# Moving the routing and the second norm of a fused attention and expert kernel to other slots of its schedule

**Trace summary.** How to read it: one execution, slowest core, us unless ns; L and a number is a source line. 1 busy time by engine, 2 the same in 40 slices (tenths; PEclk the granted TensorE clock), 3 DMA queues, 4 the chain that set the end, 5 groups by cost and what they waited for, 6 DMA issues and landing times.

```text
span 515.5 us, 13873 instructions
## 1 busy us (share of the span) xinstructions
PE 435.8 (85%) x4602; PEld 322.8 (63%) x4602; DVE 350.6 (68%) x821; ACT 272.4 (53%) x657; POOL 183.6 (36%) x189
## 2 busy tenths in 40 slices
PE   7479899877858887949768599998999999999991
PEld 5334444443524453414357489888999999999990
DVE  2276987876867767676454648796677677677670
ACT  4244987964847574656524345444554554554540
POOL 4362141523536263424250343453232322322322
PEclk9785999996978999675759789999999999999996
DMA  6766877753936442424360133344323333233221
GB/s 212 203 189 184 231 212 217 188 181 93 260 120 171 119 147 62 147 64 145 102 213 1 12 86 55 75 101 97 56 46 53 55 50 50 54 48 52 46 32 22
DMA packets 49268, 57.37 MB, mean 111 GB/s; under 512 B 4912, under 2 KB 43952, under 8 KB 49072
## 3 DMA queue, kind: packets, MB, share of 16 engines
q1 hardware_dynamic: 42048, 46.91, 31.2%
q0 software_dynamic: 7152, 9.57, 11.2%
HBM read 37.06 MB, written 19.34 MB: 109 GB/s over the span
## 4 chain that ended last, share of the span: by engine, by line
PE 59%; DVE 16%; issue 8%; DMA 6%; ACT 4%; SPq 2%; POOL 2%; DVEq 1%; ACTq 0%; POOLq 0%
PE bank L515 6%; PE banks L642 6%; PE banks L644 6%; PE banks L643 6%; PE banks L462 5%; PE bank L487 5%; PE bank L505 5%; PE bank L669 5%; PE bank L670 5%; PE bank L671 5%; DVE expert_weights L970 3%; DVE maxima L921 3%; DMA out_x<-wqkv,area 2%; DVE stats L902 2%; PE bank L626 1%
## 5 line engine op out<-in xcount | busy, mean ns | idle before, releaser
L921 DVE TENSOR_REDUCE maxima<-banks 128x2 f32<-128x512 f32 x128 | 85.7, 684 | 47.0 <-PE banks L462 46.5
L1213 POOL DMA_INDIRECT out_x<-wqkv,area x39 | 62.1, 1592 | 144.7 <-DVE wqkv L1073 126.7
L715 ACT ACTIVATE area<-banks 128x512 f32<-128x512 f32 x128 | 75.7, 597 | 47.3 <-PE banks L474 45.7
L669 PE MATMUL bank<-expert_weights,area 128*128 x312 | 85.7, 275 | 5.9 <-DVE area L1053 5.7
L800 ACT ACTIVATE area<-banks,bias 128x128 f32<-128x128 f32 x312 | 85.7, 382 | 6.5 <-PE banks L644 1.4
L671 PE MATMUL bank<-expert_weights,area 128*128 x312 | 85.6, 274 | 0.0
L670 PE MATMUL bank<-expert_weights,area 128*128 x312 | 85.6, 274 | 0.0
L789 ACT ACTIVATE wqkv<-bank 128x512 f16<-128x512 f16 x39 | 23.3, 599 | 111.1 <-PE bank L626 111.1
L1051 DVE TENSOR_SCALAR area<-area 128x512 f16<-128x512 f32 x78 | 35.3, 453 | 49.5 <-ACT area L800 49.4
L462 PE MATMUL banks<-area,expert_weights 48*128 48x256 f16 x256 | 51.9, 296 | 15.7 <-DVE maxima L921 14.8
L642 PE MATMUL banks<-wqkv,area 128*128 128x128 f16 x320 | 56.9, 223 | 2.0 <-DVE area L1082 1.2
(11 more groups left out here) (152 smaller groups left out, 912.1 us busy)
## 6 DMA issues: line engine op xcount, KB each, us to landing
weights_in<-in_w SPq DMA_DIRECT2D x32, 512.0 KB, 4.2
area<-routed_rows SPq DMA_DIRECT2D x39, 136.0 KB, 2.1
area<-k_parts SPq DMA_DIRECT2D x16, 192.0 KB, 3.9
expert_weights<-q_parts SPq DMA_DIRECT2D x16, 192.0 KB
x_in<-in_x SPq DMA_DIRECT2D x8, 256.0 KB, 3.8
area<-in_ctxT SPq DMA_DIRECT2D x8, 256.0 KB
k_parts<-area SPq DMA_DIRECT2D x8, 256.0 KB, 4.1
q_parts<-area SPq DMA_DIRECT2D x8, 256.0 KB, 2.3
```

The source lines that it names most:

```text
L669: mm(ps, hl[:, p, m, :], w_hi, start=m == 0, stop=False)
L715: A(Pe[:, h % PR, :, :], T_b[h % 2], ACT.Exp, scale=float(D) ** -0.5).then_inc(s_exp_done, 1)
L921: V.tensor_reduce(mx[:, :].rearrange("p (i s h j) -> p i s h j", i=2, s=2, j=JT)[:, h // 8, h % 2, h % 8 // 2, :], S_b[h % 2], X, ALU.max) ...
```

**Starting point.**

- median of 3 runs: 518.18 us (517.13 to 518.29)
- profiled execution: 517.27 us; span 515.5 us
- granted TensorE clock, mean of the span: 0.893 of full speed
- busy: TensorE matmuls: 435.8 us, 85%
- busy: VectorE: 350.6 us, 68%
- busy: ScalarE: 272.4 us, 53%
- busy: GpSimd: 183.6 us, 36%
- weight copy for the first tile: at about 265 us

**Task.**

```python
q, k, v = norm(x) @ Wq.T + bq, ctx @ Wk.T + bk, ctx @ Wv.T + bv      # 16 heads of 16
x = x + softmax(q k^T / 4) v @ Wo.T + bo
n = norm(x)                                                           # second norm, no scale or shift of its own
logits = n @ Wr.T                                                     # 8 experts
top_v, top_i = top_k(softmax(logits), 2);  top_v /= top_v.sum(-1)
for e in range(8):
    w_e = sum(where(top_i == e, top_v, 0), -1)
    x = x + (gelu(n @ W1[e].T + b1[e]) @ W2[e].T + b2[e]) * w_e       # 1024 hidden
```

**Change tried.**

- The bank of the logits is 6 and no longer 5, and the routing steps stand in other slots, so that in each shared bank a writer stands at least one slot behind the reader of what it overwrites: `ROWT` 51 to 63, `LOGIT` 54 to 68, `RANK` 64 to 74, `SCATTER` from 69 to 77.
- The second norm is spread: `ROOT2` 44 to 46, `NORM2` 45 to 48, `SPLIT` 47 to 56. Its result is written over `x1` and no longer over `x_res`, so it waits for the store of `x1`, and `x1` of the next batch waits for the split. `x_res` is loaded in slot 29 and no longer in 33.
- The last three batches have their own, sooner slots. The routing of the last one ends three slots later than before, and so does the second table.
- The exp of the gap is on ScalarE up to the tiles and on GpSimd behind that. A gelu of one column stands on ScalarE two slots ahead of the tiles.
- Weight chunks are loaded five slots ahead and no longer six.

```diff
-FIRST, LATE, LAST = -36, H * (B - 1) + 40, H * (B - 1) + 73
+FIRST, LATE, LAST = -36, H * (B - 1) + 40, H * (B - 1) + 76
...
-RES_IN, RES_BIAS = 33, 41
-LN2, ROOT2, NORM2, SPLIT = (43, 44), 44, (45, 46), 47
-ROWT, ROWT_OUT, LOGIT, TOP, HOT, GAP_EXP = 51, 52, 54, (55, 56), 57, 58
-WEIGHT, RANK, PLACE, SCATTER = (59, 60), 64, (65, 66), (69, 70, 71, 72)
+RES_IN, RES_BIAS = 29, 41
+LN2, ROOT2, NORM2, SPLIT = (43, 44), 46, (48, 49), 56
+SPLIT_SOONER = (0, 0, 0, 0, 0, 4, 6, 6)
+ROWT, ROWT_OUT, LOGIT, TOP, HOT, GAP_EXP = 63, 64, 68, (69, 70), 71, 72
+WEIGHT, RANK, PLACE, SCATTER = (73, 74), 74, (75, 76), (77, 78, 79, 80)
+ROWT_SOONER, CHOICE_SOONER, PLACE_SOONER = (0, 0, 0, 0, 0, 7, 10, 9), (0, 0, 0, 0, 0, 6, 6, 6), (0, 0, 0, 0, 0, 7, 0, 5)
...
-W_LOAD = [-30, -29] + [g - 6 for g in W_HIGH[2:-2]] + [H * (B - 1) + 28, H * (B - 1) + 29]
+W_LOAD = [-30, -29] + [g - 5 for g in W_HIGH[2:-2]] + [H * (B - 1) + 28, H * (B - 1) + 29]
...
-        xn2 = x_res
+        xn2 = x1
...
-        def batch_at(g, offset, own=None, whose=0):
+        def batch_at(g, offset, own=None, whose=0, sooner=None):
 
             if own is not None and g in (own, offset + H * whose):
                 return whose if g == own else None
+            if sooner is not None:
+                return next((b for b in range(B) if offset + H * b - sooner[b] == g), None)
             b, rest = divmod(g - offset, H)
...
-                     ("rowT", 6, ROWT, s_rowT_read, 1, 1), ("logit", 5, LOGIT, s_logit_read, 1, 1), ("rank", 4, RANK, s_rank_read, 1, 1),
+                     ("rowT", 6, ROWT, s_rowT_read, 1, 1), ("logit", 6, LOGIT, s_logit_read, 1, 1), ("rank", 4, RANK, s_rank_read, 1, 1),
...
                 if (b := batch_at(g, RES_IN)) is not None:
                     if b > 0:
-                        sp.wait_ge(s_row_parts, b)
+                        sp.wait_ge(s_x1_read, b)
...
                     if (b := batch_at(g, NORM2[j])) is not None:
                         act.wait_ge(s_rstd2, b + 1)
+                        act.wait_ge(s_x1_out, 16 * (b + 1))
...
+                if g < LATE and (b := batch_at(g, GAP_EXP, sooner=CHOICE_SOONER)) is not None:
+                    act.wait_ge(s_gap, b + 1)
+                    if b > 0:
+                        act.wait_ge(s_pair_weight, b)
+                    A(eg[:, :], gap[:, :], ACT.Exp).then_inc(s_exp_gap, 1)
+                if g == LATE - 2:
+                    act.wait_ge(s_minus_half, 1)
+                    A(gelu_ready[:, :], minus_half[:, 0:1], ACT.Gelu).then_inc(s_gelu_table, 1)
...
                     if b > 0:
-                        dve.wait_ge(s_x1_out, 16 * b)
-                        dve.wait_ge(s_xn2_done, 2 * b)
+                        dve.wait_ge(s_row_parts, b)
                     V.tensor_tensor(x1[:, :, :], bank_of("x1", b)[:, :].rearrange("p (j c) -> p j c", j=JT),
...
-                if (b := batch_at(g, GAP_EXP)) is not None:
+                if g >= LATE and (b := batch_at(g, GAP_EXP, sooner=CHOICE_SOONER)) is not None:
```

More of the change, by code:

```diff
@@ L51 @@
 BEFORE, NA = 5, 13
-TABLE_A, TABLE_B = [H * (BEFORE - 1) + PLACE[1] + 1 + i for i in range(4)], [H * (B - 1) + PLACE[1] + 1 + i for i in range(4)]
+TABLE_A, TABLE_B = [H * (BEFORE - 1) + PLACE[1] + 1 + i for i in range(4)], [H * (B - 1) + PLACE[1] - PLACE_SOONER[-1] + 1 + i for i in range(4)]
 PR, VR, XB, ROUTE = 8, 4, 6, 11
@@ L187, in cross_attention_moe @@
         euler = sb("euler", [P, JT])
+        gelu_ready = sb("gelu_ready", [P, 1])
         half_bank = [ctx.enter_context(nc.psum_tensor(f"banks{i}", [P, 1024], fp32)) for i in range(2)]
@@ L206, in cross_attention_moe @@
             semaphore(n) for n in ("acc_pad_out", "pad_at", "b1_in", "b2_in", "base_set", "bo_in", "bo_mm"))
-        s_ident, s_euler, s_bo_ready, s_both_hot, s_bqkv_in, s_bv_wide, s_const_set, s_consts = (
-            semaphore(n) for n in ("ident", "euler", "bo_ready", "both_hot", "bqkv_in", "bv_wide", "const_set", "consts"))
+        s_ident, s_euler, s_gelu_table, s_bo_ready, s_both_hot, s_bqkv_in, s_bv_wide, s_const_set, s_consts = (
+            semaphore(n) for n in ("ident", "euler", "gelu_table", "bo_ready", "both_hot", "bqkv_in", "bv_wide", "const_set", "consts"))
         s_ctx_in, s_down_mm, s_exp_done, s_exp_gap, s_gap, s_gelu_done = (
@@ L280, in cross_attention_moe @@
         first_use = {"k": K_FIRST[0], "v": V_FIRST[0]}
+        sooner = {"rowT": ROWT_SOONER, "logit": CHOICE_SOONER, "rank": PLACE_SOONER}
         bank_log = []
@@ L283, in cross_attention_moe @@
             for b in range(B):
-                slot = first_use.get(name, at) if b == 0 else at + H * b
+                slot = first_use.get(name, at) if b == 0 else at + H * b - sooner.get(name, [0] * B)[b]
                 bank_log.append((slot, name, b, no if slot < LATE else 7, read, per * b + plus))
@@ L574, in slot @@
                     last.then_inc(s_bo_mm, 1)
-                if (b := batch_at(g, ROWT)) is not None:
+                if (b := batch_at(g, ROWT, sooner=ROWT_SOONER)) is not None:
                     if before := bank_read_before("rowT", b):
@@ L584, in slot @@
                     last.then_inc(s_rowT_mm, 1)
-                if (b := batch_at(g, LOGIT)) is not None:
+                if (b := batch_at(g, LOGIT, sooner=CHOICE_SOONER)) is not None:
                     if before := bank_read_before("logit", b):
@@ L596, in slot @@
                     last.then_inc(s_logit_mm, 1)
-                if (b := batch_at(g, RANK)) is not None:
+                if (b := batch_at(g, RANK, sooner=PLACE_SOONER)) is not None:
                     if before := bank_read_before("rank", b):
@@ L760, in slot @@
                         act.wait_ge(s_rstd2, b + 1)
+                        act.wait_ge(s_x1_out, 16 * (b + 1))
                         A(xn2[:, j, :], x1[:, j, :], ACT.Identity, bias=shift2[:, j:j + 1],
                           scale=rstd2[:, j:j + 1]).then_inc(s_xn2_done, 1)
-                if (b := batch_at(g, ROWT_OUT)) is not None:
+                if (b := batch_at(g, ROWT_OUT, sooner=ROWT_SOONER)) is not None:
                     act.wait_ge(s_rowT_mm, b + 1)
@@ L971, in slot @@
                                            op0=ALU.mult, op1=ALU.subtract).then_inc(s_w_low, 1)
-                if (b := batch_at(g, TOP[0])) is not None:
+                if (b := batch_at(g, TOP[0], sooner=CHOICE_SOONER)) is not None:
                     dve.wait_ge(s_logit_mm, b + 1)
@@ L978, in slot @@
                     last.then_inc(s_route_steps, 1)
-                if (b := batch_at(g, TOP[1])) is not None:
+                if (b := batch_at(g, TOP[1], sooner=CHOICE_SOONER)) is not None:
                     dve.wait_ge(s_route_steps, ROUTE * b + 1)
@@ L986, in slot @@
                     V.tensor_tensor(gap[:, :], top[:, :, 1], top[:, :, 0], ALU.subtract).then_inc(s_gap, 1)
-                if (b := batch_at(g, HOT)) is not None:
+                if (b := batch_at(g, HOT, sooner=CHOICE_SOONER)) is not None:
                     dve.wait_ge(s_route_steps, ROUTE * b + 2)
@@ L997, in slot @@
                     V.tensor_tensor(both[:, :, :], hot[:, :, 0, :], hot[:, :, 1, :], ALU.add).then_inc(s_both_hot, 1)
-                if (b := batch_at(g, WEIGHT[0])) is not None:
+                if (b := batch_at(g, WEIGHT[0], sooner=CHOICE_SOONER)) is not None:
                     dve.wait_ge(s_exp_gap, b + 1)
@@ L1004, in slot @@
                     V.tensor_tensor(wt[:, :, 1], wt[:, :, 0], eg[:, :], ALU.mult).then_inc(s_pair_weight, 1)
-                if (b := batch_at(g, WEIGHT[1])) is not None:
+                if (b := batch_at(g, WEIGHT[1], sooner=CHOICE_SOONER)) is not None:
                     rows = rows_b[b % 2]
@@ L1014, in slot @@
                     V.tensor_copy(rows[:, :, R_ID].bitcast(i32), tok[:, b * JT:(b + 1) * JT]).then_inc(s_route_steps, 1)
-                if (b := batch_at(g, PLACE[0])) is not None:
+                if (b := batch_at(g, PLACE[0], sooner=PLACE_SOONER)) is not None:
                     dve.wait_ge(s_rank_mm, b + 1)
@@ L1023, in slot @@
                     V.tensor_tensor(base[:, :], ps[:, JT * E:(JT + 1) * E], base[:, :], ALU.add).then_inc(s_rank_read, 1)
-                if (b := batch_at(g, PLACE[1])) is not None:
+                if (b := batch_at(g, PLACE[1], sooner=PLACE_SOONER)) is not None:
                     V.tensor_tensor(hp[:, :, :, :], hot[:, :, :, :],
@@ L1178, in slot @@
                                     ALU.add).then_inc(s_res_ready, 1)
-                if (b := batch_at(g, GAP_EXP)) is not None:
+                if g >= LATE and (b := batch_at(g, GAP_EXP, sooner=CHOICE_SOONER)) is not None:
                     pool.wait_ge(s_gap, b + 1)
                     pool.wait_ge(s_euler, 1)
-                    if b > 0:
-                        pool.wait_ge(s_pair_weight, b)
+                    pool.wait_ge(s_pair_weight, b)
                     G.tensor_tensor(eg[:, :], euler[:, :], gap[:, :], ALU.pow).then_inc(s_exp_gap, 1)
```

(4 more changed lines are left out.)

**Estimate beforehand.** Up to 265 us the kernel was taken as bound by no single engine but by handoffs between in-order queues. Terms of 7, 4 and 3 us summed to 14 us off 518.2: predicted 504 us, range 491 to 518 us.

**Effect.** Change in run time: -4.3%.

The changed kernel took 495.31 us (495.05 to 497.34), the kernel before 518.23 us (517.13 to 518.70): a ratio of 0.957, 95% interval 0.954 to 0.960, or 22.9 us less. The profiled execution took 497.34 us with a span of 495.5 us, 20.0 us less than before.

A forecast was written before the change was run, and what follows sets the result against it.

The forecast's parts named there:

- Both waits: TensorE's 15.6 us at the rank matmul (six batches) and ScalarE's 24.9 us for the norm's shift (eight times) vanish almost wholly.
- Two batches: Attention batches of 32.1 and 33.0 us at clock 0.84: 7 us less, half of 14.5 us.
- the sparse end of the attention: Stretch of 29.1 us at clock 0.59 with 18.2 us of VectorE work: 4 us less, of 10.9 us.
- the early tiles: First tiles, 20.7 us at clock 0.75: lose one long ScalarE wait and gelu's table load, 3 us less.
- the later routing: Routing ends three slots later; tile 13's rows land at 354.8 us behind pad stores, not behind routing: nothing charged.
- The strongest way to be slower: Norm waits for x1's store, some 1 us late in eight batches, clock falls, tile 13 slips: about 523 us; slower 0.14.

**Why the forecast of 504 us (491 to 518) held, and where its terms were off.**

The main cause is one slot of one small matmul, the one that ranks a batch's rows among those of their expert. Before, it stood in the slot in which VectorE reads the attention's values out of the PSUM bank that it writes, and TensorE waited 15.6 us for that in six batches. With only that matmul and the steps that read it one slot later, the kernel fell from 519.4 to 502.5 us; with that matmul of the first five batches put back beside VectorE's reading in the changed kernel, it rose from 495.3 to 510.1 us. With the steps of the second norm alone spread over more slots the kernel took 512.3 us, with both moves 498.5 us, with the whole change 495.3 us.

The mechanism of the forecast, two waits that go, was right, and the time fell in the forecast range; but its sum of 14 us against 22.9 us measured came from terms of which one was far too small, one too large and two left out, so that the range held is in part luck.

- **Both waits vanish almost wholly: right for the attention.** TensorE's wait at the rank matmul for VectorE's reading went from 15.6 us to none (the values read there are those of two batches on, not of the next as I wrote; the sum doesn't hang on it), ScalarE's for the norm's shift from 24.9 us in eight batches to none; one of 6.7 us for the store of x1 came in its place.
- **Two batches, which took 65.1 us, give 7 us, half of what a third batch with as many matmuls took less: mis-sized.** They gave 16.4 us (48.7 us after), more than the 14.5 us that I had taken as the most. I said that a wait is worth less than its length since VectorE works on in it. It was worth more: with the rank matmul alone moved, TensorE waited 7.1 us less for VectorE's reading in these two batches (9.6 to 2.5 us), and they took 9.9 us less, 4.4 from idle time, 5.5 from the same 408 matmuls at a clock of 1.00 and no longer 0.84. VectorE had run dry in the wait as well: its own waits for TensorE's scores there went from 15.7 to 3.8 us. And behind each 4.78 us of idle TensorE the granted clock had been 0.50. With the wait left in but TensorE kept busy through it, they took 60.1 us; yet that kernel's median stayed at 517.9 us, so the clock's own share of the gain at the end isn't settled.
- **The batch ahead of the two, not in my sum, gave 4.2 us** (25.3 to 21.1 us): there is no rank matmul in it yet. With the norm alone spread it took 23.8 us, so part is the norm's; and the change moved some 20 matmuls of the routing out of it, to later batches (204 and 180 in the windows, of which the first begins 0.6 us early).
- **4 us from the sparse end of the attention, the sixth addition to the seventh, 29.1 us at a clock of 0.59: mis-sized.** It went to 28.2 us, at a clock of 0.53. With the rank matmul alone moved it did fall to 25.1 us, at 0.66; with the norm spread as well it took 28.5 us. Why the gain goes again isn't shown.
- **3 us from the early tiles, by a lost ScalarE wait and the table load: not borne out.** The tiles behind the last addition took 2.7 us less, which is no more than that stage varies from one execution to another: 232.7 us with the rank matmul alone moved and 236.7 us with filler matmuls put into its wait, though neither touches the tiles (234.2 before, 231.5 after). ScalarE's wait there (6.8 us for the shift) was swapped for one of 6.7 us, for the store of x1, and TensorE's wait behind it went from 4.0 to 5.1 us. The load of gelu's table (1.28 us) moved: before, it ran beside the first tile's matmuls (274.01 us on); after, it stands ahead of the copy of the attention's output, which began 0.25 us after the transposes that it reads had ended (249.51 and 249.76 us). So the rows show no gain near the load's length.
- **Nothing for the later routing: wrong around the first tiles.** From the seventh addition to the last the kernel lost 3.5 us (31.5 to 35.0 us); the runs with the old routing slots took 31.4 to 32.0 us there, the changed kernel with the rank matmul put back 33.1 us. Batch 4's scatter stands eight slots later, and batch 6's split must wait until it has landed, since both use one buffer of rows. Rows from the timeline after (GpSimd's split, TensorE's transpose, the table load, the copy):

```profile
244.33 0.61 POOL L1208 CAST rows<-x_attended 128x512 f16<-128x512 f32 x1 [4.24 <-DMA routed_rows<-rows,pair_row]
...
246.27 1.01 PE L589 MATMUL bank<-ident,rows 128*128 128x128 f16 x8 [5.93 <-issue]
...
248.36 1.28 ACT L783 ACT_TABLE_LOAD   x1
...
249.76 0.58 ACT L734 ACTIVATE area<-bank 128x512 f32<-128x512 f32 x1
```

  TensorE idles 5.93 us before the transpose, which waits for that split. The row's releaser is only "issue"; that it is the split is read from the code and the order of time. With the rank and the norm moved but the old routing slots, TensorE's longest wait in this stretch was 1.6 us. At tile 13 the later routing cost nothing, as I had said: TensorE waited 1.5 us for its rows before and not at all after.
- **The strongest way to be slower, each batch's norm waiting for x1's store: did not come.** The norm waited for it once, in the tiles.
- **Where the rest of the change went.** It also took most of TensorE's waits for the maxima (10.5 us between the first and seventh addition) and for the logits' bank (5.3 us) away; they are 2.3 and 0.6 us after. In their place the values' matmul waits 10.7 us for VectorE to read the rank, which stands only one slot ahead of it: VectorE comes to it up to 2.9 us after TensorE. The clock fell behind that wait too: from 132 to 134 us it was 0.50, and the two batches ran at a mean of 0.96 in 48.7 us, where with the two moves alone they ran at 1.00 in 49.2 us. That is a likely reason why the whole change and the two moves alone (498.5 us, 495.6 to 500.8) can't be told apart; no run of the whole change without this wait shows it.

**What to carry to other kernels.**

Where engines go through one slot order, look first for a writer of a shared bank that stands in the slot of another engine's reading of it; one slot between them was worth 16.9 of 519.4 us here. Price such a wait by the window it lies in, idle time and granted clock together, not by its length. After the move look for the next user of the bank: the wait may have gone to it.

**What the runs showed of the hardware.**

- In a wait of 4.78 us the granted clock went from 1.00 to 0.50 of full speed, 2.4 to 1.2 GHz, and the 16 matmuls of the values behind it took 1.94 us; with the clock at 1.00 there they took 1.07 us. The Trainium skill, "TensorE: Matmul & The Clock Gate", section "What's actually happening", says that these two are the clock's only levels and that idleness of TensorE leads to the lower; the trace agrees. With that wait filled by other matmuls the clock held 1.00 from 106 to 166 us, and yet the kernel's median stayed (517.9 beside 517.5 us).
- VectorE's weight step with two inputs in SBUF took 1.21 us as a rule; five of its 32 executions before took 2.01 us, each begun 0.23 us after the second step of GpSimd's split (1.15 us), so that it ended 1.1 us after that. The mean was 1339 ns before and 1217 ns with the norm and split alone moved. The Trainium skill, "SBUF — State Buffer", section "SBUF: two separate sides", says that such an operation and a GpSimd operation that reads SBUF hold one shared port pair in turn; the trace agrees.
